# The last turn of the experts outside its loop, and two more homes for split weight units in the layers

## The diff under test

The last turn of the experts is written out behind the loop on TensorE and ScalarE, without gathering for a further turn and without the first up product of one. VectorE keeps its loop. In the layers, unit 11 is split into the upper half of the `ff_hi`/`ff_lo` memory and unit 17 into that of `vT_hi`/`vT_lo`; the order of splits, of copies, of the output projection and of the loads follows from that. Of the load of the first expert, the order of the pieces changes.

```diff
@@ -114,7 +114,7 @@
         self.eng.wait_ge(self.sem, self.iteration * self.per + self.base + self.n)
 
 
-def ln_scale(dve, m, step, src, t, n, meanwhile=None, turn=None):
+def ln_scale(dve, m, step, src, t, n, meanwhile=None, turn=None, behind=None):
 
 
     step.done(dve.bn_stats(m.bn6[:, t, :], src))
@@ -126,6 +126,8 @@
     dve.tensor_scalar(var_eps, m.mean_var[:, t, 1:2], EPS, None, ALU.add).then_inc(m.ln_var, 1)
     if meanwhile is not None:
         step.done(meanwhile())
+    if behind is not None:
+        behind()
     dve.wait_ge(m.ln_rooted, (n - 1) * B + (t if turn is None else turn) + 1)
     step.done(dve.reciprocal(root0, m.ln_sqrt[:, t:t + 1]))
     step.wait()
@@ -725,7 +727,6 @@
 FF1_OUTS = DF // (2 * P)
 FF1_TOK = 4
 FF1_TOK_ORDER = ((0, 0), (1, 0), (0, 1), (1, 1))
-FF2_UNIT_AT = (1, 3, 6, 7)
 FF1_ORDER = (4, 5, 0, 1, 2, 3, 6, 7)
 
 
@@ -774,7 +775,7 @@
 def sp_layers(sp, m):
     sp.wait_ge(m.uv_in, 16)
     with sp.Fori(0, L) as i:
-        for k in range(RING, LU + RING):
+        for k in (*range(RING, LU + 1), LU + 2, LU + 1):
             wait_unit(sp, m.lo_done, S_LAYER + k - RING, i, LU)
             sp.dma_start(m.raw[:, k % RING, :], m.dram["w_stream"][bass.ds(i * LU + k, 1)].rearrange(
                 "a p n -> (a p) n")).then_inc(m.loaded[k % RING], 16)
@@ -784,6 +785,22 @@
                     "a r d -> (a r) d").partition_broadcast(P)).then_inc(m.rows_in, 16)
 
 
+def unit_home(m, k):
+
+    if k == U_FF1 + 1:
+        return [t[:, DF // P // 2:, :].rearrange("p (k a) n -> p k (a n)", a=2) for t in (m.ff_hi, m.ff_lo)]
+    if k == LU - 1:
+        return [t[:].rearrange("p (k a) n -> p k (a n)", a=2) for t in (m.vT_hi, m.vT_lo)]
+    return m.w_hi[k % RING], m.w_lo[k % RING]
+
+
+def home_free(m, k, i):
+
+    if k == LU - 1:
+        return m.wo_mm, i * B + B
+    return unit_used(m, {U_FF2: U_WO, LU + U_WQ: U_FF2}.get(k, k - RING), i)
+
+
 def by_block(bank):
     return bank[:].rearrange("p (k t) -> p k t", t=P)
 
@@ -803,8 +820,11 @@
     def layer(i, final=False):
 
         def unit(k):
-            act.wait_ge(*unit_used(m, k - RING, i))
-            split_hi(act, m, S_LAYER + k, i, LU)
+            if k == U_FF1 + 1:
+                act.wait_ge(m.sc_mm, (i + 1) * SG)
+            else:
+                act.wait_ge(*home_free(m, k, i))
+            split_hi(act, m, S_LAYER + k, i, LU, unit_home(m, k)[0])
 
         for u in range(2):
 
@@ -880,10 +900,11 @@
         vector_hi(0)
         transposed(5)
         vector_hi(1)
+        unit(10)
+        unit(11)
+        vector_hi(2)
         transposed(7)
-        vector_hi(2)
         vector_hi(3)
-        unit(10)
 
         def normed_hi(b):
             act.wait_ge(m.h1T_mm, i * B + b + 1)
@@ -891,7 +912,6 @@
                 m.h1T_hi, 1)
 
         ln_root(act, m, i * 2 + 3, 0)
-        unit(11)
         normed_hi(0)
         unit(12)
         ln_root(act, m, i * 2 + 3, 1)
@@ -900,6 +920,7 @@
             act.activation(m.p_lay[:, n, :], m.bank[FF1_TOK_BANKS[n]][:], ACT.Copy).then_inc(m.ff1_tok_act, 1)
             if n == 0:
                 normed_hi(1)
+        unit(14)
         unit(13)
         for p, f in enumerate(FF1_ORDER):
             act.wait_ge(m.ff1_mm, i * FF1_OUTS + p + 1)
@@ -909,14 +930,16 @@
                 last = act.activation(m.ff_t[:, p % 2, t * B * P:(t + 1) * B * P], pairs(m.bank[FF1_BANKS[f]])[:, t, :],
                                       ACT.Relu, bias=m.ff1_bias_sb[:, bass.ds(i, 1), 2 * f + t])
             last.then_inc(m.relu_done, 1)
-            if p in FF2_UNIT_AT:
-                unit(U_FF2 + FF2_UNIT_AT.index(p))
+            if p == 5:
+                unit(15)
+                unit(17)
+        unit(16)
         if final:
             return
+        unit(20)
         unit(18)
         ln_root(act, m, i * 2 + 4, 0)
         unit(19)
-        unit(20)
         ln_root(act, m, i * 2 + 4, 1)
 
     with act.Fori(0, L - 1) as i:
@@ -964,7 +987,7 @@
         own = Step(dve, m.dve_step_l, 0, i, 32)
 
         def unit(k):
-            split_lo(dve, m, S_LAYER + k, i, LU)
+            split_lo(dve, m, S_LAYER + k, i, LU, *unit_home(m, k))
 
         for b in range(B):
             dve.wait_ge(m.hT_hi_done, i * B + b + 1)
@@ -1048,18 +1071,16 @@
         transposed(4)
         normed(7)
         vector_lo(1)
+        unit(9)
         transposed(6)
-        vector_lo(2)
-        unit(9)
-        vector_lo(3)
         unit(10)
 
-        def layer_norm(dst, t, n, g, b, sem):
+        def layer_norm(dst, t, n, g, b, sem, behind_scale=None):
 
             src = m.s_tok[:, t, :]
             own.wait()
             ln_scale(dve, m, own, src, t, n, lambda: dve.scalar_tensor_tensor(
-                src, src, m.mean_var[:, t, 0:1], m.rows[:, g, :], ALU.subtract, ALU.mult))
+                src, src, m.mean_var[:, t, 0:1], m.rows[:, g, :], ALU.subtract, ALU.mult), behind=behind_scale)
             own.wait()
             dve.scalar_tensor_tensor(dst[:, t, :], src, m.rstd[:, t:t + 1], m.rows[:, b, :], ALU.mult, ALU.add).then_inc(
                 sem, 1)
@@ -1069,7 +1090,9 @@
         for b in range(B):
             dve.wait_ge(m.wo_mm, i * B + b + 1)
             own.done(dve.tensor_tensor(m.s_tok[:, b, :], m.bank[WO_BANKS[b]][:], m.h_tok[:, b, :], ALU.add))
-            layer_norm(m.s_tok, b, i * 2 + 3, ROW_G1, ROW_B1, m.h1_ready)
+            if b == 0:
+                vector_lo(2)
+            layer_norm(m.s_tok, b, i * 2 + 3, ROW_G1, ROW_B1, m.h1_ready, None if b else lambda: vector_lo(3))
             if b == 0:
                 unit(11)
             dve.wait_ge(m.h1T_hi, i * B + b + 1)
@@ -1088,17 +1112,21 @@
             dve.wait_ge(m.ff_hi_done, i * FF1_OUTS + p + 1)
             dve.tensor_tensor(m.ff_lo[:, 2 * f:2 * f + 2, :].rearrange("p k t -> p (k t)"), m.ff_t[:, p % 2, :],
                               hi.bitcast(F32), ALU.subtract).then_inc(m.ff_lo_done, 1)
-            if p in FF2_UNIT_AT:
-                unit(U_FF2 + FF2_UNIT_AT.index(p))
+            if p == 5:
+                unit(15)
+                unit(17)
+        unit(16)
         if final:
             last_norms(own)
             return
+        unit(20)
         unit(18)
         for b in range(B):
             dve.wait_ge(m.ff2_mm, i * B + b + 1)
             own.done(dve.tensor_tensor(m.s_tok[:, b, :], m.bank[FF2_BANKS[b]][:], m.rows[:, ROW_BF, :], ALU.add))
             layer_norm(m.h_tok, b, i * 2 + 4, ROW_G2, ROW_B2, m.h_ready)
-            unit(19 + b)
+            if b == 0:
+                unit(19)
         assert own.n == own.per, own.n
 
     with dve.Fori(0, L - 1) as i:
@@ -1129,7 +1157,7 @@
 
         def unit(k):
             wait_unit(pe, m.lo_done, S_LAYER + k, i, LU)
-            return m.w_hi[k % RING], m.w_lo[k % RING]
+            return unit_home(m, k)
 
         for u in range(2):
 
@@ -1231,10 +1259,6 @@
         scores(7)
         transposed(1)
         value_rows(1, 1)
-        for g in range(SG):
-            values(g)
-            if g + 2 < SG:
-                transposed(g + 2)
 
         def normed_by_feature(b):
             pe.wait_ge(m.h1_ready, i * B + b + 1)
@@ -1242,13 +1266,12 @@
                           m.ident[:]).then_inc(m.h1T_mm, 1)
 
 
-        for b in range(B):
+        def output_rows(b):
             for u in range(2):
                 w_hi, w_lo = unit(U_WO + u)
-                if u == 0:
-                    pe.wait_ge(m.vT_lo_done, i * 4 + 2 * b + 2)
+                pe.wait_ge(m.vT_lo_done, i * 4 + 2 * b + u + 1)
                 for k in range(KT):
-                    if (b, u, k) == (1, 1, KT - 1):
+                    if (b, u, k) == (1, 1, KT - 2):
                         normed_by_feature(0)
                     last = three_passes(pe, m.bank[WO_BANKS[b]][:], m.vT_hi[:, KT * u + k, b * P:(b + 1) * P],
                                         m.vT_lo[:, KT * u + k, b * P:(b + 1) * P], w_hi[:, k, :], w_lo[:, k, :],
@@ -1257,6 +1280,14 @@
                     last.then_inc(m.wo_mm, 1)
                 elif b == B - 1:
                     last.then_inc(m.wo_half, 1)
+
+        for g in range(SG):
+            values(g)
+            if g + 2 < SG:
+                transposed(g + 2)
+            if g == 4:
+                output_rows(0)
+        output_rows(1)
 
         def hidden_by_token(n):
             u, b = FF1_TOK_ORDER[n]
@@ -1407,18 +1438,26 @@
     return eng.value_load(m.n_turns[0:1, 0:1], min_val=E, max_val=E + EXTRA)
 
 
+def last_turn(eng, m):
+
+    eng.wait_ge(m.table_ready, 1)
+    return eng.value_load(m.last_turn[0:1, E:E + 1], min_val=E - 1, max_val=E + EXTRA - 1)
+
+
 def sp_moe(sp, m):
     def first_expert(k):
         sp.dma_start(m.piece[k].rearrange("p k n -> p (k n)"), m.dram["w_stream"][L * LU + k]).then_inc(
             m.piece_loaded[k], 16)
 
     sp.wait_ge(m.ff1_mm, L * FF1_OUTS)
-    for k in range(3 * RING, EU):
-        first_expert(k)
-    for k in range(RING):
-        sp.wait_ge(*unit_used(m, LU - RING + k, L - 1))
```

(45 more changed lines are left out.)

## The computation

```python
x = x + xattn(layernorm(x), ctx, mask)            # 16 heads of 32
h = layernorm(x)
for i in range(4):                                # the four layers
    q, k, val = split(h @ W_qkv[i])               # 16 heads of 64
    kr = r @ W_r[i]
    prob = softmax(((q + u) @ k.T + (q + v) @ kr.T) / 8)
    vec = prob @ val
    h = layer_norm(h + vec @ W_o[i], ln1_g[i], ln1_b[i])
    ff = relu(h @ W_ff1[i] + b_ff1[i]) @ W_ff2[i] + b_ff2[i]
    h = layer_norm(ff, ln2_g[i], ln2_b[i])
x = x + h
t = layernorm(x)                                  # 256 tokens, top 2 of 8 experts
x = x + sum(gate_e * ((silu(t @ w0[e]) * (t @ w1[e])) @ wo[e]) for e in top2)
```

## The kernel as it stood

| | |
|---|---|
| median of three runs | 1218.27 us |
| profiled execution, its own time / its span | 1219.56 us / 1217.6 us |
| TensorE busy | 1146.4 us, 94% of the span |
| VectorE / ScalarE busy | 640.4 us (53%) / 535.9 us (44%) |
| mean granted TensorE clock | 0.982 |
| DMA, mean over the span | 162 GB/s |
| chain that ended last | TensorE 77%, VectorE 10%, ScalarE 5%, issue 4%, DMA 3% |

### Profiler output for the unedited kernel

One profiled execution on the slowest core, in us unless ns is written; L12 is line 12 of the kernel. 1 busy time (PEld: TensorE's weight loads), 2 busy tenths in 40 slices (PEclk: granted clock), 3 DMA queues, 4 the chain that ended last, 5 costly groups with the idle time before them and its releaser, 6 DMA issues.

```text
span 1217.6 us, 18903 instructions
## 1 busy us (share of the span) xinstructions
PE 1146.4 (94%) x7288; PEld 791.9 (65%) x7289; DVE 640.4 (53%) x1144; ACT 535.9 (44%) x908; POOL 46.8 (4%) x14
## 2 busy tenths in 40 slices
PE   4999899999989999999999999999699999999988
PEld 4885677865768878987898788878333333333333
DVE  4307962048849777976797779777521112111111
ACT  4213672216757745783587358744122112211211
POOL 2110001300040000000000000000000000000000
PEclk9999999999999999999999999999699999999999
DMA  8000020000047244624461456246505509959994
GB/s 309 13 1 1 2 106 35 1 1 1 2 149 276 71 173 174 250 69 172 172 245 74 160 184 229 90 145 243 233 0 198 215 31 365 423 236 403 422 422 195
DMA packets 28666, 197.53 MB, mean 162 GB/s; under 512 B 3664, under 2 KB 4176, under 8 KB 4944
## 3 DMA queue, kind: packets, MB, share of 16 engines
q1 hardware_dynamic: 28624, 196.95, 41.9%
HBM read 196.42 MB, written 0.52 MB: 162 GB/s over the span
## 4 chain that ended last, share of the span: by engine, by line
PE 77%; DVE 10%; ACT 5%; issue 4%; DMA 3%; SPq 0%; DVEq 0%; ACTq 0%
PE bank L1639 14%; PE bank L79 14%; PE bank L80 13%; PE bank L81 13%; PE bank L1668 7%; PE bank L583 5%; PE bank L608 3%; DMA raw<-w_stream 3%; ACT w_hi L88 3%; PE bank L1192 2%; DVE w_lo L97 2%; PE bank L631 2%; DVE s_own L514 2%; DVE raw L514 1%; PE bank L1601 1%
## 5 line engine op out<-in xcount | busy, mean ns | idle before, releaser
L97 DVE TENSOR_TENSOR w_lo<-raw,w_hi 128x2048 fp32r<-128x2048 f32 x71 | 163.8, 2307 | 29.3 <-ACT w_hi L88 29.0
L88 ACT ACTIVATE w_hi<-raw 128x2048 fp32r<-128x2048 f32 x75 | 143.2, 1920 | 35.7 <-PE bank L81 35.3
L1639 PE MATMUL bank<-piece,xg 128*64 128x512 f32 x520 | 141.1, 595 | 0.0
L79 PE MATMUL bank<-hT_hi,w_hi 128*128 128x256 f32 x384 | 109.4, 285 | 5.6 <-DVE hT_lo L971 5.6
L80 PE MATMUL bank<-hT_lo,w_hi 128*128 128x256 f32 x384 | 108.6, 283 | 0.0
L81 PE MATMUL bank<-hT_hi,w_lo 128*128 128x256 f32 x384 | 108.6, 283 | 0.0
L1639 PE MATMUL bank<-raw,xg 128*64 128x512 f32 x328 | 100.9, 618 | 6.0 <-DMA raw<-w_stream 5.5
L1668 PE MATMUL bank<-piece,hidden_T 128*64 128x512 f32 x416 | 94.4, 595 | 0.0
L1572 DVE TENSOR_TENSOR y_lo<-bank,y_hi 128x512 fp32r<-128x512 f32 x13 | 9.0, 692 | 156.8 <-ACT y_hi L1477 156.8
L540 DVE COPY v_all<-bank 128x512 f32<-128x512 f32 x32 | 22.1, 692 | 124.9 <-PE bank L81 124.9
L1563 DVE TENSOR_TENSOR hidden<-bank,silu 128x512 f32<-128x512 f32 x26 | 18.0, 692 | 118.8 <-PE bank L1639 118.8
(11 more groups left out here) (243 smaller groups left out, 2365.1 us busy)
## 6 DMA issues: line engine op xcount, KB each, us to landing
raw<-w_stream SPq DMA_DIRECT2D x96, 1024.0 KB, 4.8
piece<-w_stream SPq DMA_DIRECT2D x72, 1024.0 KB, 13.1
raw<-ctx_t SPq DMA_DIRECT2D x8, 1024.0 KB, 7.1
rows<-layer_rows SPq DMA_DIRECT2D x4, 1280.0 KB, 6.6
raw<-w_cross SPq DMA_DIRECT2D x4, 1024.0 KB, 6.4
v_all<-mask SPq DMA_DIRECT2D x1, 1024.0 KB, 6.8
x_res<-x SPq DMA_DIRECT2D x1, 512.0 KB, 3.7
out<-x_res SPq DMA_DIRECT2D x1, 512.0 KB, 2.8
```

Source lines behind the costliest of these rows:

```text
L79: pe.matmul(out, w_hi, m_hi, start=first, stop=False)
L88: act.activation(dst[:].rearrange("p k n -> p (k n)"), m.raw[:, s % RING, :], ACT.Copy).then_inc(m.hi_done[s % RING], 1)
L97: eng.tensor_tensor(l_[:].rearrange("p k n -> p (k n)"), m.raw[:, s % RING, :], h[:].rearrange("p k n -> p (k n)").bitcast(F32), ALU.subtr ...
L1639: last = pe.matmul(m.bank[group][strip(s), :], xg_rows(k), m.piece[2 * group + s][:, k, :], start=k == 0, stop=k == KT - 1, tile_position= ...
```

## Forecast, written ahead of the run

TensorE, busy for 94% of the span, was taken to bound layers and tail. Layers: 9 us of waits less 4 us in the attention, 5 us net; with the tail 10 us. Predicted 1209 us, between 1203 and 1215 us.

## On the chip

Faster: a run takes 1.5% less time than it did.

| | before | after |
|---|---|---|
| median (4 runs each) | 1217.95 us | 1200.86 us |
| lowest to highest | 1215.65 to 1219.12 us | 1200.16 to 1201.28 us |
| ratio, 95% interval | | 0.9845 [0.9824, 0.9865] |
| profiled execution, time / span | 1219.56 / 1217.6 us | 1201.28 / 1199.4 us |
| TensorE busy | 1146.4 us | 1137.9 us |

The kernel is 17.1 us faster by the medians; the two profiled executions differ by 18.2 us of span. The forecast was 1209 us and at best 1203 us.

What follows compares the result with a forecast made beforehand.

Steps and rivals of the forecast that it cites:

- The tail: End of the experts' last turn: dropping the unneeded gather, transposes and first up product saves 5.0 us; transfers do not catch it.
- The waits in the layers: TensorE's idle gaps: 4 of 7.0 (first feed-forward product), 2.5 of 4.4 (layer start), 2.5 of 3.1 us (second) go: 9 us.
- The cost in the attention: Unit 9's earlier split ahead of an attention copy, and the last odd copy behind another, cost 1 us a layer, 4 us.
- The way to 1221 us: Mid-attention splits of units 9 to 11 delay copies, 16.8 us against 14 gained; 0.06 given for slower by over 0.3%.
- The clock: TensorE's granted clock in the layers: the prediction had no term for it and took it as constant.

## Looking back

### Why the prediction was right on the places and wrong on the size

The forecast was 1209 us, 9 us faster, with a range down to 1203 us. It measured 1200.86 us, 17.1 us faster (ratio 0.9845, 0.9824 to 0.9865).

**Main cause.** In the layers TensorE waited at three places for a result of VectorE or ScalarE that came late because of the split of a weight unit, whose high part ScalarE makes and whose low part VectorE makes from it. With the two new homes and the new order of work these splits hold it up less or not at all, and 11.0 of the 15.7 us of such waits went: 7.0 to 1.8 us ahead of the first feed-forward product, 5.6 to 2.9 us at the start of a layer, 3.1 us to nothing ahead of the second feed-forward product. With the layers' part of the change alone the kernel took 1204.42 us (ratio 0.9874). The largest piece is unit 11's own home, the upper half of the feed-forward memory: with that home taken back (and units 13 and 14 in their old order), the first wait returned to 7.0 us and the kernel took 1207.42 us. VectorE's part of that split still stands directly ahead of the subtraction that TensorE needs; what the home removes is the wait for ScalarE's part, which had to follow the last use of unit 8 (0.68 us a layer before, 1.21 us with the home taken back, none in the changed kernel). Three more products of the output projection behind the transposes then cover another 0.7 us a layer; this part is read from the traces and was not undone alone. The home of unit 17, with the order of units 18 to 20, is worth 2.7 us by the waits: with it and the load order of the first expert taken back the kernel took 1203.92 us.

**The tail: right, a little large.** The step was that a gather, transposes and an up product of 5.0 us leave the end of the chain and that transfers do not catch the gain. 4.0 us left it; the up product had also covered a copy of ScalarE, of which 0.8 us is now waited for. With the tail alone the kernel was at a ratio of 0.9977 (0.9961 to 0.9992), and its profile shows 3.9 us.

**The waits in the layers: right, a little small.** The step said 9 of 14.5 us would go (15.7 us with the first layer's). 11.0 us went. Of the 3.1 us all went where 2.5 were given: no split stands any more between the relus that this product needs (argued from the order; it was not undone alone). For the wait ahead of the first feed-forward product 5.2 us went where 4 were given, and at the start of a layer 2.7 where 2.5 were.

**The cost in the attention: wrong, and the first failed step.** The step was: "unit 9 must now be ready earlier and its split stands ahead of a copy in the attention", 1 us a layer, 4 us. It measured nothing: in the changed kernel TensorE waits 0.6 us in all for VectorE's copies of transposed probabilities, as before. The way to 1221 us that the prediction named, with 16.8 us of such waits, did not come about either. The step looked at VectorE's order alone. Between the split and the value product that needs the copy, TensorE now has 24 products of the output projection, started every 0.23 us, 5.5 us in all, against 2.3 us of splitting. That the danger was real is seen with the projection put back behind the attention and the splits left early: a wait of 2.1 us a layer at a value product, and 1217.12 us, with part of that loss through the clock. The two halves of the change were priced as if apart, where one covers the other.

**The clock: put at nothing, the second failed step.** Behind the wait of 1.76 us ahead of the first feed-forward product the granted clock fell from 2.4 to 1.2 GHz for 3.4 us in layers 2 to 4 of the profiled execution, at 1.63 us each, 4.9 us, and it does so in none of the changed kernel's. The clock row of the profile's page, by slices of 30 us, shows nine tenths or more there, and the prediction took it as constant. That the falls need TensorE to be idle there was shown by putting useless products into the wait: no result came earlier, the clock did not fall in the profiled layers and by its mean (0.985 to 0.986) in none of ten runs, and the kernel was faster by a ratio of 0.9975 (0.9961 to 0.9989). On the page "TensorE: Matmul & The Clock Gate" of the Trainium skill, the section "HAM oscillation — how this bites in real kernels" describes a loop whose recurring waits bring the clock down again and again; this case's trace agrees in part, since behind the recurring wait of 1.76 us it fell in three layers of four. The wait alone does not decide it. By the mean clock (0.982 or less) it fell so in about 14 of 25 runs of the kernel before, and with unit 11's home taken back the same wait of 1.8 us stood in all four layers while the clock fell in none of them in the profiled execution and, by the mean clock, in none of four runs. So the 4.9 us belong to the profiled pair; for the medians the useless products were worth 2.7 us. What decides whether one and the same wait brings the clock down was not tried.

**Given back.** The experts return 1.2 us at their start, where the low clock lasts longer into the first up product, and 0.7 us after the last wait for weights, where it lasts 6.8 us in place of 3.4 us. The forecast had nothing for that.

In sum for the profiled pair: forecast 9 - 4 + 5.0 = 10 us, of which the stated 1209 us kept 9; found 11.0 + 4.9 + 0.2 unassigned - 1.9 + 4.0 = 18.2 us. The unneeded 4 us for the attention and the missing 4.9 us for the clock are the larger part of the difference. The time lies 2.1 us under the range's lower end of 1203 us; a forecast and range lower by the 4 us of the attention would have held it.

### What to carry to other kernels

Where the bounding engine has a short wait, ask which unrelated instruction stands ahead of the one it waits for, and whether that instruction is late because its buffer is not free yet: memory of another tensor that is unused at that time can be the home that lets it run earlier. Follow its inputs too: here it helped that the part made by the other engine was ready early. Price a moved instruction against what every engine does in the new order, since work that the same change moves beside it can cover its cost. And a wait that recurs in a loop can cost more than its length through the clock, so read the granted clock in windows of a few microseconds behind it, and in several runs.

### What the runs showed of the hardware

- A wait of TensorE of 1.76 us was followed, in three of the four layers of a profiled execution, by 3.4 us at 1.2 GHz, in which products of 128x512 started every 0.43 us in place of 0.23 us: 1.63 us more each time. With 1.5 us of useless products in it, it was followed by none.
- The same wait had such falls behind it in some layers and runs and not in others. By the mean granted clock the kernel before divides into 14 runs at 0.979 to 0.982 (mean time 1221.0 us) and 11 at 0.984 to 0.988 (mean 1218.3 us). The difference, 2.7 us, is less than three falls of 1.63 us. The two profiled variants of that kernel without a fall in the layers (the last turn alone written out, and the wait filled) began their layers 1.1 to 1.4 us later and waited longer for weights in the experts (7.1 and 6.7 us for 5.5 us), which may be a part of it; this stays open.
- A stretch of low clock need not move with the work in it: at the start of the experts the work came 16.1 us earlier and the clock rose from 1.2 to 2.4 GHz about 13.6 us earlier, which cost 1.2 us.
